# Attention kernel on eight cores: ScalarE copies all transposed probabilities out of PSUM, VectorE none

**Profiler page.** How to read it: one execution, slowest core, us unless ns; L and a number is a source line. 1 busy time by engine, 2 the same in 40 slices (tenths; PEclk the granted TensorE clock), 3 DMA queues, 4 the chain that set the end, 5 groups by cost and what they waited for, 6 DMA issues and landing times.

```text
span 3230.3 us, 62625 instructions; the slowest of 8 cores (3226.0 to 3230.3 us)
## 1 busy us (share of the span) xinstructions
PE 3102.8 (96%) x20896; PEld 1658.4 (51%) x20896; DVE 2026.4 (63%) x4528; ACT 1319.7 (41%) x2678; POOL 53.7 (2%) x105
## 2 busy tenths in 40 slices
PE   4789999999999999999999999988999999999999
PEld 1335555555555555555555555555544444444444
DVE  3648878888887887887887888788611111111111
ACT  4315555555555555555555555556500000000000
POOL 1000000000000000000000000000000000000000
PEclk9899999999999999999999999999999999999999
DMA  9611111111111111111111111115454344434441
GB/s 156 107 27 34 37 34 23 36 36 36 36 34 34 28 34 34 36 37 34 33 26 35 36 36 36 36 29 174 118 126 106 102 113 111 107 100 115 111 108 70
DMA packets 70295, 206.60 MB, mean 64 GB/s; under 512 B 7904, under 2 KB 24032, under 8 KB 57056
## 3 DMA queue, kind: packets, MB, share of 16 engines
q0 software_dynamic: 14544, 102.93, 19.2%
q1 hardware_dynamic: 55440, 99.66, 9.0%
HBM read 255.67 MB, written 49.81 MB: 95 GB/s over the span
## 4 chain that ended last, share of the span: by engine, by line
PE 86%; DVE 7%; issue 3%; ACT 2%; DMA 1%; another core or an unknown queue 0%; DVEq 0%; POOL 0%; ACTq 0%; SPq 0%; POOLq 0%
PE pp L325 36%; PE pp L446 27%; PE p_pt L402 7%; PE ps L393 6%; PE p_o L419 6%; DVE negm L786 2%; PE pp L433 1%; DMA const_sb<-consts 1%; DVE xn L636 1%; DVE xn L640 1%; PE sx L310 1%; PE sy L311 1%; ACT pr L563 1%; DVE pr L775 1%; DVE ps L784 0%
## 5 line engine op out<-in xcount | busy, mean ns | idle before, releaser
L325 PE MATMUL pp<-xn,wg 128*128 128x512 bf16 x6144 | 1559.1, 380 | 0.4 <-DVE xn L640 0.4
L786 DVE TENSOR_REDUCE negm<-ps 128x1 f32<-128x1024 f32 (+7 forms) x768 | 701.0, 913 | 91.2 <-PE ps L393 31.5
L325 PEld LDWEIGHTS pp<-xn,wg 128*128 128x128 bf16 x6144 | 540.6, 98 | 395.0 <-issue 5.5
L446 PE MATMUL pp<-xn,wg 128*128 128x512 bf16 x2816 | 631.2, 379 | 0.7 <-ACT xn L578 0.6
L563 ACT ACTIVATE pr<-ps,negm 128x1024 bf16<-128x1024 f32 (+7 forms) x512 | 478.6, 935 | 171.6 <-DVE negm L786 160.3
L808 DVE TENSOR_TENSOR outst<-pp,ost 128x512 f32<-128x512 f32 x128 | 88.5, 692 | 705.1 <-PE pp L446 705.1
L446 PEld LDWEIGHTS pp<-xn,wg 128*128 128x128 bf16 x2816 | 266.9, 98 | 321.8 <-issue 19.6
L402 PEld LDWEIGHTS p_pt<-const_sb,pr 128*128 128x128 bf16 x4352 | 300.0, 98 | 215.4 <-issue 62.2
L402 PE MATMUL p_pt<-const_sb,pr 128*128 128x128 bf16 x4352 | 368.1, 219 | 41.8 <-DVE vt L679 22.5
L597 ACT ACTIVATE ost<-pp 128x512 bf16<-128x512 f32 x120 | 71.7, 597 | 800.4 <-PE pp L433 800.4
L419 PEld LDWEIGHTS p_o<-ptt,vt 128*128 128x128 bf16 x4352 | 299.3, 98 | 141.9 <-issue 1.8
(11 more groups left out here) (77 smaller groups left out, 1474.3 us busy)
## 6 DMA issues: line engine op xcount, KB each, us to landing
wg<-Wblk POOLq DMA_DIRECT2D x48, 1024.0 KB, 9.7
xs<-xT SPq DMA_DIRECT2D x128, 256.0 KB, 4.1
outT<-outst SPq DMA_DIRECT2D x128, 256.0 KB, 3.4
wg<-Wo_blk POOLq DMA_DIRECT2D x22, 1024.0 KB, 11.3
xn<-xC POOLq DMA_DIRECT2D x16, 1024.0 KB, 68.0
OTs<-ost SPq DMA_DIRECT2D x124, 128.0 KB, 1.7
xn<-OTs SPq DMA_DIRECT2D x4, 3968.0 KB, 15.2
wgx<-Wo_blk POOLq DMA_DIRECT2D x10, 1024.0 KB, 11.2
```

The lines of the kernel that those rows point to most:

```text
L325: mm = t.matmul(p_pr[p % 2][:], wg[o % 2][:, hb * 128:(hb + 1) * 128], xn[c][:, hb * TC:(hb + 1) * TC], start=(hb == 0), stop=(hb == NHB - 1))
L446: mm = t.matmul(p_pr[k % 2][:], wo[nb % 3][:, h * 128:(h + 1) * 128], xn[c][:, h * TC:(h + 1) * TC], start=(h == 0), stop=(h == NQH - 1))
L786: v.tensor_reduce(negm[:, k:k + 1], p_s[s % 2][:, 0:nb * 128], AX.X, ALU.max, negate=True).then_inc(s_max, 1)
```

**Old kernel.**

| | before |
|---|---|
| median of 3 runs | 3232.52 us |
| the profiled execution | 3231.84 us, span 3230.3 us on its slowest core |
| TensorE (PE) busy | 3102.8 us, 96% |
| VectorE (DVE) busy | 2026.4 us, 63% |
| ScalarE (ACT) busy | 1319.7 us, 41% |
| the chain that ended last | PE 86%, DVE 7%, issue 3%, ACT 2% |

**Task.**

```python
xn = _layernorm(x)                                   # x: (8, 2048, 4096)
q, k, v = xn @ Wq.T, xn @ Wk.T, xn @ Wv.T            # 32 query heads, 8 key/value heads of 128
q, k = rope(q), rope(k)
attn = softmax(causal(q @ k.T / sqrt(128)))
s = (attn @ v) @ Wo.T
g = silu(routed_lora(xn))                            # 4 experts of rank 16, the top 2 of each token
x = x + s * g
```

**Patch.** Which engine copies the transposed chunks.

`on_scalar` now holds for every chunk. ScalarE does all 768 copies from `p_pt` to `ptt`, VectorE none, and the waits and counts follow from the same function. Positions in the step, buffers and all other work stay.

```diff
 def on_scalar(s):
 
-    return s % 2 == 1
+    return True
```

**Effect.** About level: a run takes 0.25% less time than it did.

| | before | after |
|---|---|---|
| median time | 3232.52 us | 3224.31 us |
| ratio of the runs compared | | 0.9975, 95% interval 0.9965 to 0.9985 |
| the profiled execution: span of a core, median of the eight | 3228.5 us | 3219.8 us |
| VectorE busy, ScalarE busy (page) | 2026.4, 1319.7 us | 1827.6, 1614.3 us |
| the chain that ended last | PE 86%, DVE 7% | PE 89%, DVE 4% |

The kernel is 8.2 us faster, 0.25%. For the kernel after, core 3 is shown, the same as before.

The account below looks back on a forecast made before the run. TensorE was taken to bound the dense stretch and VectorE the packed one; no gain in the first and 3 to 5 us in the second gave 3,229 us, between 3,212 and 3,250, within 2% at 0.94.

Parts of the forecast that it names:

- Over the dense stretch I expect no change: Dense-matmul stretch: TensorE sets the pace, neither ScalarE nor VectorE limits, and the longer copy is in time; gain nothing.
- "3 to 5 us" in the packed stretch: From 2,100 us on: VectorE paces the steps; relieving it of copies wins 3 to 5 us of some 38.
- the limit then mostly passes to ScalarE: Packed stretch: ScalarE goes from 30 to about 41 of 50 us, its exponentials behind copies, so the limit mostly changes engine.
- The "some 38" us: Winnable TensorE waits ahead of transposes from 2,100 us on: 28.8 us without named releaser and 9.0 on VectorE's copy.
- ScalarE's added work: Over 2,080 us of attention, 384 moved copies add some 335 us to ScalarE: 55% busy to about 71%.
- The rival: Packed stretch: copy and exponential in one ScalarE queue outlast VectorE's steps; with first output gates 20 to 30 us lost, 3,257.

**Why the prediction was nearly right, and where it fell short.**

The forecast was 3,229 us, between 3,212 and 3,250, and "within 2%"; 3224.31 us came out. The direction was right, and so was "within 2%". The gain was put at 3.5 us and is 8.2: one term was put at nothing and is 3.0, the other was put at 3 to 5 and is 5.3.

**The main cause.** VectorE was late, and the change made it early; that ScalarE does the copies is only how. In the packed stretch, where some steps have no dense matmuls, VectorE was busy for 44 of 50 us and paced TensorE. The change took some 20 us of copies off it there and won 5.3 us (213.2 to 207.9 us). With all copies on ScalarE but work of the same length left with VectorE, 0.6 us of that remained; with the copies on VectorE and three multiplications of the rotation left out, 6.4 us were won. In the dense stretch (255 to 2,045 us, every step filled with projection matmuls) the other 3.0 us were won: in ten of 28 heads TensorE was held up by 0.06 to 0.36 us ahead of one set of transposes, since VectorE's copy of a 1,024-column chunk stood behind its row maximum. Moving that one copy per head removed these waits, and so did moving all others, or moving all and giving VectorE other work instead.

**"Over the dense stretch I expect no change": wrong by 3.0 us.** The prediction left the dense stretch out of the gain. It reasoned from shares (TensorE 393 of 400 us, VectorE 330) and asked whether ScalarE's copy would be in time. It did not ask whether VectorE's was. A share of 82% doesn't show that one copy per head begins only after a row maximum of 1.23 us, and that this just misses the next transposes in some heads. It could have been seen in a timeline around the widest chunks: in eight of the ten heads the row of those transposes named VectorE's copy as what they waited for, for 0.18 to 0.20 us.

**"3 to 5 us" in the packed stretch: 5.3, just above.** That VectorE paces it was right. That the limit then mostly passes to ScalarE is not shown: TensorE's waits for the copy there are now ScalarE's, 8.5 us where 9.0 were VectorE's and 1.8 ScalarE's, but ScalarE itself waits 76.5 us for transposes, against 22.8 before. The waits without a named releaser, 28.8 us before, are 22.2 after. The "some 38" us that could be won counted waits twice: the 28.8 us are those of the weight loads and the 9.0 those of the matmuls behind them, and of TensorE's 10.8 us of waits for a copy 10.4 lie within the former. Counted once, TensorE's waits ahead of transposes were 29.5 us before, and which part of them could be won was not worked out: that 3 to 5 came near to 5.3 is in part luck.

**ScalarE's added work: right.** The estimate was 335 us; its copies went from 251.8 to 586.8 us. In the dense stretch both engines were to be about 71% busy; they are 70% (ScalarE) and 73% (VectorE). The 1,024-column copy takes 1.02 us on ScalarE and 0.69 on VectorE. The Trainium skill's page "VectorE: DVE Perf Modes", section "The TRN2 errata", gives for a read out of PSUM 172 cycles at 1.2 GHz on ScalarE and 120 at 0.96 GHz on VectorE, each plus the columns divided by the speed-up of the mode; with no speed-up on ScalarE and one of 2 on VectorE that makes an estimate of 0.997 and 0.658 us, and the trace has 2 to 5% more.

**ScalarE did not become the new limit.** The rival, that copy and exponential in one queue would cost 20 to 30 us, did not come: ScalarE stands at 39 of 50 us in the packed stretch. The copy's extra third of a microsecond does cost at one place per packed head, where the wait before a transpose grew from 0.13 to 0.43 us.

**Order matters in both directions.** Putting the row maximum of one chunk per dense head behind the copy, with no work moved, removed the ten waits (3.08 us) and made the scores of each head start 1.1 us or more later, behind its exponential: the kernel took 31.5 us longer. On the timelines VectorE takes its work strictly in program order; the Trainium skill says the same of the ScalarE and VectorE queues ("strict FIFO", page "PSUM — Partial Sum Buffer", section "Engine vs sequencer instructions"), and the trace agrees: a copy whose transposes had ended at 2129.96 began at 2131.24 us, after the row maximum.

**What to carry to other kernels.**

Judge an engine that feeds the bottleneck by its lateness at single steps, not by its share: at 82% busy VectorE still delayed TensorE in ten steps, and moving either that one copy or the copies ahead of it was enough. Where the feeding engine paces a stretch, look for what can be taken off it in that stretch alone: 44 of 384 moved copies brought the whole packed gain. A single shortened wait proves little, since in a paced stretch the time comes back as the next wait; take the work off and measure the stretch.

**What was unexpected.**

- With the copies off VectorE's path but its load kept, TensorE's waits for copies in the packed stretch were just those after the change (8.5 us, 15 times), and still 4.7 of the 5.3 us came back, for the most part as waits ahead of scores and of transposes that need VectorE's scaled probabilities.
- Work ahead of the row maximum weighs more than a copy at the head of the step: some 14 us of multiplications left out brought 6.4 us, some 20 us of copies 5.3. What part of this is the place in the order and what part ScalarE's longer copy was not told apart.
- A stretch between two fixed matmuls repeats within 0.2 us on all undisturbed cores, while the start varies by up to 4 us: differences of 1 us could be read there that the whole time's intervals (0.9963 to 1.0022 for the kernel with one moved copy per head) do not resolve.
